# Routed tiles of 10 batches in place of 12 in a four-layer conditional network

**Profiler page.** The page is one execution under the profiler, slowest core; times in us unless marked ns, Lnnn a source line. Parts: engine busy times, 40 slices in busy tenths (PEclk is TensorE's granted clock), DMA queues, the critical chain, the costliest instruction groups (busy, mean ns, idle before and its releaser), DMA issues.

```text
span 388.8 us, 9405 instructions
## 1 busy us (share of the span) xinstructions
PE 360.3 (93%) x2271; PEld 315.7 (81%) x2273; DVE 300.8 (77%) x615; ACT 244.8 (63%) x599; POOL 247.5 (64%) x933
## 2 busy tenths in 40 slices
PE   6799988999999999999999889999899986999946
PEld 3566666779999999999999789998567756999946
DVE  3799998866888888789999576767857766888752
ACT  4777756554555555566666445555954667999942
POOL 1478756601587877778989657684476620788950
PEclk9999999999999999999999999999989999999996
DMA  7908998383587878689989976750440235898705
GB/s 254 412 20 312 426 428 374 163 334 154 193 352 272 337 261 332 235 306 260 335 236 276 250 242 249 269 216 2 137 175 2 113 135 244 359 372 365 287 2 216
DMA packets 17765, 96.30 MB, mean 248 GB/s; under 512 B 5186, under 2 KB 5738, under 8 KB 12906
## 3 DMA queue, kind: packets, MB, share of 16 engines
q1 hardware_dynamic: 17738, 95.98, 67.2%
HBM read 62.36 MB, written 15.47 MB: 200 GB/s over the span
## 4 chain that ended last, share of the span: by engine, by line
PE 43%; DVE 19%; issue 12%; ACT 10%; POOL 6%; DMA 4%; POOLq 3%; SPq 1%; DVEq 1%; ACTq 0%
PE ps L1194 36%; DVE ps L900 7%; POOL residual L527 6%; ACT hidden_hi L584 5%; DVE ps L885 3%; DMA expert_weights<-expert_weights_split 3%; PE ps L1372 2%; PE ps L1466 2%; ACT w_bot L648 2%; DVE hidden_lo L904 1%; POOLq L519 1%; DMA b<-in_b_layer 1%; ACT hidden_hi L567 1%; POOLq L527 1%; PE ps L1201 1%
## 5 line engine op out<-in xcount | busy, mean ns | idle before, releaser
L1194 PE MATMUL ps<-tile_x,expert_weights 128*128 128x384 f32 x672 | 138.0, 340 | 2.9 <-DMA expert_weights<-expert_weights_split 2.7
L1194 PEld LDWEIGHTS ps<-tile_x,expert_weights 128*128 128x128 f32 x672 | 115.2, 188 | 9.8 <-issue 3.4
L469 POOL TENSOR_TENSOR residual<-residual,tile_out 128x32 f32 x336 | 76.7, 268 | 42.8 <-DVE tile_out L910 42.8
L584 ACT CAST hidden_hi<-ps 128x384 fp32r<-128x384 f32 x112 | 53.8, 481 | 75.7 <-DVE ps L900 74.1
L904 DVE TENSOR_TENSOR hidden_lo<-ps,hidden_hi 128x384 fp32r<-128x384 f32 x112 | 62.5, 558 | 30.4 <-ACT hidden_hi L584 27.6
L459 POOL CAST tile_x<-x_hi_lo 128x64 fp32r x336 | 65.8, 249 | 21.7 <-issue 21.2
L1194 PE MATMUL ps<-hidden_hi,expert_weights 128*128 128x384 f32 x224 | 75.4, 337 | 1.0 <-DVE hidden_lo L904 1.0
L900 DVE TENSOR_TENSOR ps<-gelu_out,ps 128x384 f32<-128x384 f32 x112 | 62.1, 555 | 4.6 <-ACT gelu_out L579 3.5
L1194 PE MATMUL ps<-x_hi_lo,shared_weights 128*128 128x512 f32 (+1 forms) x192 | 53.9, 408 | 7.8 <-DVE hidden_lo L889 5.4
L579 ACT ACTIVATE gelu_out<-ps 128x384 f32<-128x384 f32 x112 | 55.7, 498 | 4.4 <-PE ps L1194 4.4
L1194 PEld LDWEIGHTS ps<-x_hi_lo,shared_weights 128*128 128x128 f32 x192 | 35.0, 188 | 21.2 <-DVE hidden_lo L889 10.4
(11 more groups left out here) (163 smaller groups left out, 540.0 us busy)
## 6 DMA issues: line engine op xcount, KB each, us to landing
expert_weights<-expert_weights_split SPq DMA_DIRECT2D x28, 1536.0 KB, 6.9
tile_weights<-w_hi_lo SPq DMA_DIRECT2D x23, 770.5 KB, 3.7
expert_weights_split<-expert_weights SPq DMA_DIRECT2D x8, 1536.0 KB, 9.2
weight_stage<-in_w_layer SPq DMA_DIRECT2D x8, 768.0 KB, 7.3
w_hi_lo<-in_w_layer SPq DMA_DIRECT2D x8, 384.0 KB, 7.1
x_raw<-in_x_feature SPq DMA_DIRECT2D x4, 512.0 KB, 6.2
x_slots<-in_x_feature SPq DMA_DIRECT2D x1, 2048.0 KB, 9.0
out<-out_rows SPq DMA_DIRECT2D x8, 256.0 KB, 2.0
```

What stands on the lines that cost most here:

```text
L469: last = pool.tensor_tensor(row, row, zs[:, par, q, :], ALU.add)
L584: act.copy(hh[:, c, 0:NT], bank(2 * c + 1, NT)).then_inc(f_hi, 1)
L1194: last = pe.matmul(out, w[a], m[b], start=start and n == 0, stop=stop and n == 2)
```

**Timings so far.**

| | before |
|---|---|
| time, median of 3 runs | 394.26 us (391.56 to 395.69) |
| profiled execution, its own time | 390.61 us |
| its span | 388.8 us |
| PE busy | 360.3 us (93%) |
| PEld busy | 315.7 us (81%) |
| DVE busy | 300.8 us (77%) |
| POOL busy | 247.5 us (64%) |
| ACT busy | 244.8 us (63%) |
| DMA queue q1 | 95.98 MB, 67.2% of 16 engines |
| chain that ended last | PE 43%, DVE 19%, issue 12%, ACT 10% |

**Computes.**

```python
def _gemma_mlp(x, gate_w, up_w, down_w):       # 128 -> 512 -> 128
    g = jnp.einsum('bsh,hi->bsi', x, gate_w)
    u = jnp.einsum('bsh,hi->bsi', x, up_w)
    return jnp.einsum('bsi,ih->bsh', jax.nn.gelu(g, approximate=True) * u, down_w)

rw = jax.nn.softmax(router_logits, axis=-1)    # one row of 8 logits per batch
w, sel = jax.lax.top_k(rw, 2)
w = w / w.sum(axis=-1, keepdims=True)
dense_w = zeros((B, E)).at[arange(B)[:, None], sel].add(w)
out = sum over e of dense_w[:, e] * _gemma_mlp(x, skill_gate[e], skill_up[e], skill_down[e])
x = x + out + _gemma_mlp(x, shared_gate, shared_up, shared_down)
# then an adapter layer, a batch-wise weighted layer and a top-1 expert layer, each x = x + layer(x)
```

**Change tried.** The tile holds 10 batches, so the number of tiles T0 becomes (256 + 8 x 9) // 10 = 32 in place of (256 + 8 x 11) // 12 = 28; a tile's operations have 320 columns in place of 384, and the slots are 320 in place of 336. Everything that follows from TB and T0 (the routing tables, the gathers and adds, the loads of expert weights, the loop counts) changes with it. The second line keeps the start of the residual where it was.

```diff
-TB = 12
+TB = 10
 TB3, TB3_SHIFT = 8, 3
 T0 = (B * TOPK + E * (TB - 1)) // TB
 T3 = (B + E * (TB3 - 1)) // TB3
@@
         RB = RX + BUFS * 2 * W0 * 4
-        RC = RB + BP * 2 * S * 4 + 1024
+        RC = RX + 73728
         RW = RC + BP * S * 4
```

**Forecast.** It took the vector loop and TensorE, both at 1.57 us a chunk, to bound the routed layer. +1.5 (loop) and +2 (transfers) minus about 0.5 (shorter last tile, fewer shared stalls) gave 3 us more: 397 us, range 391.5 to 403.

**Outcome.** Slower: a run takes 4.5% more time than it did.

The kernel with 10 batches a tile took 412.05 us against 394.98 us for the kernel before, medians of four runs each: a ratio on record of 1.0448, interval 1.0376 to 1.0521 (the quotient of the medians is 1.043). It is slower, and outside the forecast range. The two profiled executions lie a little further apart, 411.74 and 390.61 us, with spans of 410.0 and 388.8 us. Of these 21.2 us, 19.8 lie in the routed layer: from its first matmul to the end of its last it went from 88.2 to 273.5 us before (185.4 us) and from 87.9 to 293.1 after (205.2 us).

What follows compares the result with a forecast made beforehand.

Steps and rivals of the forecast that it cites:

- GpSimd is off the path: Routed layer: GpSimd has 32 fewer copies and adds in all, off the path; no time counted for it.
- The vector loop: Routed layer's multiply, cast, subtraction: 1.57 falls to 1.39 us a chunk; 128 chunks take 178 us, 1.5 us more.
- The strongest way to faster: Routed layer: matmuls set most chunks at 1.33 us, transfers keeping up; 170 us, 6 less, 388 us total; faster: chance 0.15.
- The transfers: Where layer 2 weights also move: 5.8 us of transfers a tile against 5.55, 2 us more over some ten tiles.

**Why the prediction was wrong.**

**The main cause.** The changed kernel is paced by GpSimd's loads of batch numbers into registers. With 10 batches a tile, rows of the table are 40 bytes, so every second row starts 8 bytes past a multiple of 16 (counted from the table's start), and its two loads take 2.28 us; the others take 1.03. With 12 batches rows were 48 bytes and each load took 0.81 us. GpSimd's round for a tile grew to 6.36 us, 32 x 6.36 = 203.5 us, and the routed layer went from 185.4 to 205.2 us, 19.8 of the 21.2 us between the two profiled spans. Keeping the rows 48 bytes apart, so that the same 10 entries are loaded in 1.03 us each time, brought the layer to 193.7 us; what was left lay beside transfers of a later layer's weights, told below. Moving the table of the kernel before by 8 bytes, and nothing else, made its loads 2.72 us and its layer 246.9 us, and it took 451.34 us against 389.3.

**The step that failed: "GpSimd is off the path".** The prediction counted 32 fewer copies and adds in all and left GpSimd there. It was off the path before, with 41.7 us of waits for VectorE in 27 waits, about 1.5 us a tile. But it priced only the engine's work, not the sequencer's: two register loads a tile, whose length depends on how the row lies. The copies and adds did shrink, from 2.21 and 2.56 us a tile to 1.84 and 2.14; four gaps of 0.66 to 1.90 us in every two tiles took more than that. Before, most of an 0.81 us load passed while the operations ahead of it still ran, and the gap ahead of the copies was 0 to 0.20 us.

The Trainium skill, in DMA: Bandwidth & Descriptors, section "Latency and other measured facts", gives a `tensor_load` a floor of about 600 ns; the 0.81 us of the kernel before lies above it and so agrees, and the shortest load of 8 entries in its last layer, 0.57 us, lies about there. The Trainium skill, in Runtime: NRT & Kernel Launch, section "Instruction fetch mechanics", puts a load of registers, there from HBM ahead of a kernel, at about 200 ns a register even in bulk. The loads here read SBUF: the unaligned ones come near that figure, 2.28 / 10 and 2.72 / 12 = 0.23 us an entry, while the aligned one of 12 entries takes 0.81 / 12 = 0.07 us, and the measurement decides.

**The vector loop: right.** The forecast took 1.39 us a chunk for multiply, cast and subtraction at 320 columns; 1.38 us were measured where GpSimd did not hold the loop up. With aligned loads and the stacking transfers (those that stack the layer 2 weights beside six tiles of the routed layer) moved behind the last expert load, 32 tiles of 10 took 184.3 us in the routed layer, against 182.2 us for 28 tiles of 12 with the same move: +2.1 us in single profiled runs, where the prediction had +1.5. So fewer columns and more tiles do nearly cancel in that layer. The strongest way to faster, matmuls setting most chunks at 1.33 us, did not occur: in a kernel of 10 batches whose loads read 12 aligned entries TensorE, catching up after a late load of weights, started six chunks 1.32 us apart, but the multiplies beside them stayed 1.39 us apart. The totals of the two kernels with that move lie further apart than their layers, 399.43 and 391.24 us: in the profiled runs 1.2 us more lie ahead of the layer, where the kernel of 10 also sets its table to zero, and 3.1 us behind it, where TensorE waited 5.1 us for the stacked weights in place of 2.6. Which part of this the 10 batches cause is not shown.

**The transfers: right in kind, mis-sized, and hidden.** The prediction gave 2 us to the DMA engines where the layer 2 weights move. In the changed kernel it was nothing: moving the stacking transfers away left its routed layer at 204.9 against 205.2 us, since GpSimd was slower than they were. Once the loads are fast the same transfers cost 9.4 us in the profiled runs (193.7 against 184.3; nearer 6 by the medians), because a tile wants its expert's weights every 5.7 us and gets them late: six tiles took 43.1 us in place of 34.1, with 8.4 us of TensorE's waits for weights among them. So repairing the loads alone gave back only part: that kernel took 401.36 us, 1.0281 of the kernel before, and with aligned loads of 12 entries, of 0.81 us each, 405.73 us, 1.0384. Two limits lie one behind the other, and their costs don't add. The kernel with the faster loads of the two waited longer for weights beside the stacking, 11.8 against 8.4 us; why stays open.

**What to carry to other kernels.**

An engine that is off the path by 1.5 us a tile can be put on it by its sequencer: ask for register loads, branches and waits as well as for the engine's busy time, and whether a new size moves the start of what they read. When a tile's size changes, keep the rows of index tables at a fixed, aligned distance (here 48 bytes) and load from there. And when one limit is removed, look for the next right behind it before adding up gains: here 6 to 9 us of late weights waited behind the slow loads.

**What the runs showed of the hardware that was not expected.**

The time of GpSimd's load of registers from SBUF depends strongly on where it starts. Of 12 entries it took 0.81 us from a multiple of 16 bytes and 2.72 us from 8 bytes past one, both counted from the start of the table; of 10 entries, 1.03 and 2.28 us. That more entries can load faster than fewer (12 in 0.81, 10 in 1.03 us) would fit pieces of 16 bytes with the rest entry by entry, but the pieces themselves are seen in no trace.
